# First layer's node update, its norm and the second layer's projection as one stage that hands on tile by tile

### What does this kernel compute?

```python
def layer_norm(x, w, b):
    mu = jnp.mean(x, axis=-1, keepdims=True)
    var = jnp.mean(jnp.square(x - mu), axis=-1, keepdims=True)
    return (x - mu) * jax.lax.rsqrt(var + LN_EPS) * w + b

def gatv2_layer(x, Ws, bs, Wd, bd, attn, src, dst):
    hs = (x @ Ws + bs).reshape(N, H, HD)
    hd = (x @ Wd + bd).reshape(N, H, HD)
    hs_e = hs[src]
    e = jax.nn.leaky_relu(hs_e + hd[dst], SLOPE)
    logits = jnp.einsum('ehd,hd->eh', e, attn)
    m = jax.ops.segment_max(logits, dst, num_segments=N)
    ex = jnp.exp(logits - m[dst])
    s = jax.ops.segment_sum(ex, dst, num_segments=N)
    alpha = ex / s[dst]
    out = jax.ops.segment_sum(alpha[..., None] * hs_e, dst, num_segments=N)
    return jax.nn.elu(out).reshape(N, DM)
h = x
for l in range(L):      # L = 2, N = 1250, DM = 768, H = 8
    h_new = gatv2_layer(h, Wsrc[l], bsrc[l], Wdst[l], bdst[l], attn[l], src, dst)
    h = layer_norm(h_new + h, ln_w[l], ln_b[l])
return layer_norm(h, on_w, on_b)
```

### What does the change do?

The three stages become one, `Mid`, in one block. The norm is computed per tile (VectorE sums in the update's second instruction, ScalarE squares with an accumulator, GpSimd takes the reciprocal root by Newton steps, VectorE applies it in two instructions). VectorE runs the update up to two tiles ahead of the projection (`MID_LEAD`); per tile it issues the head products of tile t+3, the update of t+2, the handling of the `Wd` product of t, the norm of t+1, and the handling of the `Ws` product of t. TensorE keeps its order: `Wd` product of t, transposes of t+1, `Ws` product of t; the transposes now wait for that tile's norm. The weights are loaded at the stage's start. The root's code is moved out of the later head stage to a function, `root`.

```diff
--- before.py
+++ after.py
@@ -1375,67 +1375,256 @@
             add(NG - 1, (NG - 1) % R)
 
 
-def node_update(nc, K, l, A):
+class Mid:
+
+
+    def __init__(self, nc, K, A, ctx):
...
+        self.weights_in = [sem(f"weights_in{i}") for i in range(2)]
+        self.Wd, self.Ws = sb("Wd", [P, KC, DM]), sb("Ws", [P, KC, DM])
+        self.brow = sb("brow", [P, 2, DM])
+        self.arow = sb("arow", [P, DM])
+        self.hT = sb("hT", [P, 2, KC, P])
+        self.row = sb("row", [P, 2, 2, HW])
+        self.prod = sb("prod", [P, DM])
+        self.rest = sb("rest", [P, ROW])
+        self.rs = sb("rs", [P, NT, H])
+        self.total, self.less, self.ssq, self.r, self.t = (sb(n, [P, NT]) for n in ("total", "less", "ssq", "r", "t"))
+        self.m = Arena(K.lg[:, :, :].rearrange("p g x -> p (g x)")).take([P, 2, DM])
+        self.acc4 = K.acc[:, :, :].rearrange("p t (a n) -> p t a n", a=2)
+        self.psT = ctx.enter_context(nc.psum_tensor("mid_psT", [P, 2, 512], F32))
+        self.psP = [ctx.enter_context(nc.psum_tensor(f"mid_psP{i}", [P, 2, 512], F32)) for i in range(2)]
+
+    def sync(self, sp):
+        K, A = self.K, self.A
+        sp.dma_start(K.lnw[:, :], bcast(A["L0_gnn_ln_w"][0], P)).then_inc(self.norm_rows_in, 16)
+        sp.dma_start(K.lnb[:, :], bcast(A["L0_gnn_ln_b"][0], P)).then_inc(self.norm_rows_in, 16)
+        for i, (w, dram) in enumerate(((self.Wd, "L0_gnn_Wdst"), (self.Ws, "L0_gnn_Wsrc"))):
+            sp.dma_start(w[:, :, :], A[dram][1].rearrange("(k p) n -> p k n", p=P)).then_inc(self.weights_in[i], 16)
+            if i == 0:
+                sp.dma_start(self.brow[:, 1, :], bcast(A["L0_gnn_bdst"][1], P)).then_inc(self.rows_in, 16)
+                sp.dma_start(self.arow[:, :], bcast(A["L0_gnn_attn"][1].rearrange("h d -> (h d)"), P))\
+                  .then_inc(self.rows_in, 16)
+        sp.dma_start(self.brow[:, 0, :], bcast(A["L0_gnn_bsrc"][1], P)).then_inc(self.rows_in, 16)
+        for t in range(NT):
+
+            sp.wait_ge(self.row_made, 2 * t + 2)
+            sp.dma_start(K.hs_tab[t * P:(t + 1) * P, :], self.row[:, 0, :, :].rearrange("p a n -> p (a n)"))\
+              .then_inc(self.table_out, 16)
+        sp.wait_ge(self.table_out, 16 * NT)
+
+    def gpsimd(self, pool):
+        step = Chain(pool, self.polished)
+        for t in range(NT):
+
+            pool.wait_ge(self.squares_made, t + 1)
+            root(pool, step, self.ssq[:, t:t + 1], self.r[:, t:t + 1], self.t[:, t:t + 1])
+            pool.sem_inc(self.roots_made, 1)
+
+    def pe(self, pe):
+        K = self.K
+
+        def turn(t):
+            pe.wait_ge(self.normalised, t + 1)
+            if t >= 1:
+
+                pe.wait_ge(self.hT_made, t)
+            for k in range(KC):
+                last = pe.transpose(self.psT[:, k // 3, (k % 3) * P:(k % 3 + 1) * P], K.h[:, t, k * P:(k + 1) * P],
+                                    K.ident[:, :])
+            last.then_inc(self.turned, 1)
+
+        def project(t, i, s, W):
+            if t == 0:
+
+                pe.wait_ge(self.weights_in[i], 16)
+            if t >= 1:
+
+                pe.wait_ge(self.row_made, 2 * (t - 1) + i + 1)
+            for n in range(2):
+                for k in range(KC):
+                    last = pe.matmul(self.psP[s][:, n, 0:HALF], self.hT[:, t % 2, k, :], W[:, k, n * HALF:(n + 1) * HALF],
+                                     start=(k == 0), stop=(k == KC - 1))
+            last.then_inc(self.proj_made, 1)
+
+        turn(0)
+        for t in range(NT):
+            pe.wait_ge(self.hT_made, t + 1)
+            project(t, 0, 1, self.Wd)
+            if t + 1 < NT:
+                turn(t + 1)
+            project(t, 1, 0, self.Ws)
+
+    def act(self, act):
+        K = self.K
+
+        def low(t):
+
+            act.wait_ge(self.out_made, t + 1)
+            m = self.m[:, t % 2, :].rearrange("p (a n) -> p a n", a=2)
+            act.activation(m, self.acc4[:, t, :, 0:HALF], ACT.Relu, scale=-1.0).then_inc(self.low_made, 1)
+            act.wait_ge(self.low_made, t + 1)
+            act.activation(m, m, ACT.Exp, scale=-1.0).then_inc(self.exp_made, 1)
+
+        def square(t):
+
+            act.wait_ge(self.mean_made, t + 1)
+            act.activation(self.acc4[:, t, :, 0:HALF], K.h[:, t, :].rearrange("p (a n) -> p a n", a=2), ACT.Square,
+                           bias=self.less[:, t:t + 1], accum_out=self.ssq[:, t:t + 1]).then_inc(self.squares_made, 1)
+
+        def take_h(t):
+            act.wait_ge(self.turned, t + 1)
+            if t >= 2:
+
+                act.wait_ge(self.proj_made, 2 * (t - 1))
+            act.activation(self.hT[:, t % 2, :, :].rearrange("p (a k) n -> p a (k n)", a=2), self.psT[:, :, 0:3 * P],
+                           ACT.Copy).then_inc(self.hT_made, 1)
+
+        for t in range(MID_LEAD + 1):
+            low(t)
+            if t >= 1:
+                square(t - 1)
+            if t == MID_LEAD - 1:
+                take_h(0)
+        for t in range(NT):
+            if t + MID_LEAD + 1 < NT:
+                low(t + MID_LEAD + 1)
+            if t + MID_LEAD < NT:
+                square(t + MID_LEAD)
+            if t + 1 < NT:
+                take_h(t + 1)
+
+    def dve(self, dve):
+        K = self.K
+        step = Chain(dve, self.stepped)
+
+        def mean_of_heads(t):
+            for a in range(2):
+                o = self.acc4[:, t, a, 0:HALF].rearrange("p (h d) -> p h d", d=HD)
+                r = self.rs[:, t, a * HH:(a + 1) * HH].rearrange("p (h d) -> p h d", d=1).broadcast_to([P, HH, HD])
+                last = dve.tensor_tensor(o, o, r, ALU.mult)
+            last.then_inc(self.out_made, 1)
+
+        def update(t):
+            o = self.acc4[:, t, :, 0:HALF]
+            h = K.h[:, t, :].rearrange("p (a n) -> p a n", a=2)
+            dve.wait_ge(self.exp_made, t + 1)
+            step(dve.scalar_tensor_tensor(out=o, in0=o, scalar=0.0,
+                                          in1=self.m[:, t % 2, :].rearrange("p (a n) -> p a n", a=2),
+                                          op0=ALU.max, op1=ALU.add))
+            step(dve.scalar_tensor_tensor(out=h, in0=o, scalar=-1.0, in1=h, op0=ALU.add, op1=ALU.add,
+                                          accum_out=self.total[:, t:t + 1]))
+            dve.tensor_scalar(self.less[:, t:t + 1], self.total[:, t:t + 1], -1.0 / DM, None, ALU.mult)\
+               .then_inc(self.mean_made, 1)
+
+        def layer_norm(t):
+            dve.wait_ge(self.roots_made, t + 1)
+            h = K.h[:, t, :]
+            if t == 0:
+                dve.wait_ge(self.norm_rows_in, 32)
+            step(dve.scalar_tensor_tensor(out=h, in0=h, scalar=self.less[:, t:t + 1], in1=K.lnw[:, :],
+                                          op0=ALU.add, op1=ALU.mult))
+            dve.scalar_tensor_tensor(out=h, in0=h, scalar=self.r[:, t:t + 1], in1=K.lnb[:, :],
+                                     op0=ALU.mult, op1=ALU.add).then_inc(self.normalised, 1)
+
+        def take_row(t, i, s):
+
+            dve.wait_ge(self.proj_made, 2 * t + i + 1)
+            if s == 0 and t >= 1:
+
+                dve.wait_ge(self.table_out, 16 * t)
+            row, rest = self.row, self.rest
+            step(dve.tensor_tensor(row[:, s, :, 0:HALF], self.psP[s][:, :, 0:HALF],
+                                   self.brow[:, s, :].rearrange("p (a n) -> p a n", a=2), ALU.add))
+
+            step(dve.tensor_tensor(self.prod[:, :].rearrange("p (a n) -> p a n", a=2), row[:, s, :, 0:HALF],
+                                   self.arow[:, :].rearrange("p (a n) -> p a n", a=2), ALU.mult))
+            step(dve.tensor_reduce(rest[:, 0:H], self.prod[:, :].rearrange("p (h d) -> p h d", h=H), AX.X, ALU.add))
+            linear = dve.tensor_scalar(row[:, s, :, HALF:HW], rest[:, 0:H].rearrange("p (a h) -> p a h", a=2),
+                                       (1 + SLOPE) / 2, None, ALU.mult)
+            if s == 0:
+                linear.then_inc(self.row_made, 1)
+                return
+            step(linear)
+            full = row[:, 1, :, :].rearrange("p a n -> p (a n)")
+            step(dve.tensor_copy(K.hdp[:, t, 0, :], full))
+            step(dve.tensor_tensor(rest[:, :], full, K.hdp[:, t, 0, :], ALU.subtract))
+            step(dve.tensor_copy(K.hdp[:, t, 1, :], rest[:, :]))
+            step(dve.tensor_tensor(rest[:, :], rest[:, :], K.hdp[:, t, 1, :], ALU.subtract))
+            dve.tensor_copy(K.hdp[:, t, 2, :], rest[:, :]).then_inc(self.row_made, 1)
+
+        for a in range(2):
+            step(dve.tensor_scalar(self.rs[:, :, a * HH:(a + 1) * HH], self.acc4[:, :, a, HALF:HW], 1e-30, None, ALU.max))
+        step(dve.reciprocal(self.rs[:, :, :], self.rs[:, :, :]))
+        mean_of_heads(0)
+        for t in range(MID_LEAD):
+            mean_of_heads(t + 1)
+            update(t)
+            if t >= 1:
+                layer_norm(t - 1)
+        dve.wait_ge(self.rows_in, 48)
+        for t in range(NT):
+            if t + MID_LEAD + 1 < NT:
```

(133 more changed lines are left out.)

### What did one profiled run look like?

How to read it: one execution, slowest core, us unless ns; L and a number is a source line. 1 busy time by engine, 2 the same in 40 slices (tenths; PEclk the granted TensorE clock), 3 DMA queues, 4 the chain that set the end, 5 groups by cost and what they waited for, 6 DMA issues and landing times. The chain is left out here.

```text
span 2804.2 us, 49511 instructions
## 1 busy us (share of the span) xinstructions
PE 2434.8 (87%) x8580; PEld 1348.1 (48%) x8581; DVE 1820.5 (65%) x7091; ACT 1266.8 (45%) x4233; POOL 986.8 (35%) x1273
## 2 busy tenths in 40 slices
PE   4997999839992798999948996798799999999995
PEld 2554555425551464555524553454455555555552
DVE  5887999959998555999977997758322222222221
ACT  1006999928885002999947886630000000000000
POOL 0104666537771101666627775310011111111110
PEclk9999999969996899999978998898899999999997
DMA  4006888738883002888857886211642462244223
GB/s 151 21 29 208 267 267 264 222 108 306 304 301 103 29 29 101 263 266 262 264 164 270 305 306 203 68 61 52 229 138 46 135 206 45 45 133 129 45 45 78
DMA packets 136852, 453.28 MB, mean 162 GB/s; under 512 B 19825, under 2 KB 43794, under 8 KB 136702
## 3 DMA queue, kind: packets, MB, share of 16 engines
q0 software_dynamic: 69664, 328.90, 37.5%
q1 hardware_dynamic: 67122, 123.66, 13.5%
HBM read 418.18 MB, written 38.30 MB: 163 GB/s over the span
## 5 line engine op out<-in xcount | busy, mean ns | idle before, releaser
L949 POOL DMA_INDIRECT lg_hse<-hs_table,src_columns x368 | 353.4, 960 | 447.7 <-POOLq L806 304.0
L1047 PE MATMUL lg_ps<-hd_parts,lg_ohT 128*128 x2208 | 439.0, 329 | 50.8 <-ACT lg_ohT L1095 27.1
L1147 DVE CUSTOM_DVE_ANT_0 lg_tt<-lg_tt,lg_arow 128x96 f32<-128x96 f32 x2208 | 408.9, 247 | 0.0
L1047 PEld LDWEIGHTS lg_ps<-hd_parts,lg_ohT 128*128 128x128 bf16 x2208 | 209.0, 97 | 309.3 <-issue 190.4
L2459 ACT ACTIVATE h<-h 128x512 f32<-128x512 f32 x46 | 28.9, 629 | 705.1 <-DVE h L2494 705.1
L1051 PE MATMUL lg_ps<-lg_hse,ident 128*128 128x388 f32 x736 | 301.2, 491 | 0.0
L2380 PE MATMUL routed_psG<-expert_weights,h 128*128 x552 | 250.1, 603 | 11.2 <-issue 11.2
L1312 PE MATMUL ag_ps<-ag_msg,ag_oh 128*128 128x388 f32 x736 | 242.9, 493 | 11.9 <-ACT ag_msg L1327 11.9
L1312 PE MATMUL ag_ps<-expert_weights 128*128 128x388 f32 x736 | 242.8, 493 | 11.7 <-ACT expert_weights L1327 11.7
L2415 PE MATMUL routed_psY<-expert_weights,h 128*128 x736 | 246.6, 489 | 2.5 <-DVE h L2508 2.5
L2380 PE MATMUL routed_psU<-expert_weights,h 128*128 x552 | 244.5, 592 | 0.0
(11 more groups left out here) (404 smaller groups left out, 3967.8 us busy)
## 6 DMA issues: line engine op xcount, KB each, us to landing
lg_dstrow<-sorted_dst SPq DMA_DIRECT2D x184, 128.0 KB, 4.9
expert_weights<-in_L_ffn_Wu_dram SPq DMA_DIRECT2D x9, 1536.0 KB
expert_weights<-in_L_ffn_Wg_dram SPq DMA_DIRECT2D x9, 1536.0 KB
expert_weights<-in_L_ffn_Wd_dram SPq DMA_DIRECT2D x9, 1536.0 KB
hs_table<-proj_row SPq DMA_DIRECT2D x20, 388.0 KB, 2.3
lg_hse<-hs_table,src_columns POOLq DMA_INDIRECT x368, 5.2
Wd<-in_L_gnn_Wdst_dram SPq DMA_DIRECT2D x2, 2304.0 KB, 8.8
Ws<-in_L_gnn_Wsrc_dram SPq DMA_DIRECT2D x2, 2304.0 KB, 14.2
```

Source lines behind the costliest of these rows:

```text
L949: self.pool.indirect_dma_start(self.hse[:, k, j, :], None, self.K.hs_tab, bass.IndirectOffsetOnAxis(ap=self.K.srccol[:, 2 * n + j:2 * n + ...
L1047: last = pe.matmul(ps[q][j][:, a, 0:HW], ohT[:, k % ONEHOT_SLOTS, j * P:(j + 1) * P], K.hdp[:, bass.ds(b, 1), part_, a * HW:(a + 1) * HW], ...
L1147: last = dve.tensor_tensor_reduce(out=t4[:, x // HH, cols], in0=t4[:, x // HH, cols], in1=arow[:, x // HH % 2, cols], scale=1.0, scalar=0. ...
```

### How long did it take before?

| | |
|---|---|
| median of 3 runs | 2806.38 us (2802.47 to 2807.67) |
| profiled execution | 2805.93 us, span 2804.2 us |
| mean granted TensorE clock | 0.943 of full |
| PE busy | 2434.8 us (87%) |
| PEld busy | 1348.1 us (48%) |
| DVE busy | 1820.5 us (65%) |
| ACT busy | 1266.8 us (45%) |
| POOL busy | 986.8 us (35%) |

### What did the forecast say?

TensorE's order was taken to bound the second part, VectorE with ScalarE the first. 2806.4 us - 54 us (earlier start) + 114 us (nine tiles of 12.7 us) = about 2866 us, range 2848 to 2882 us.

### What happened to the run time?

New time over old: 1.0165, so slower.

| | before | after |
|---|---|---|
| median | 2805.54 us (2802.47 to 2807.67, 4 runs) | 2851.34 us (2851.19 to 2852.73, 4 runs) |
| profiled execution, span | 2805.93 us, 2804.2 us | 2851.26 us, 2849.5 us |
| PE busy | 2434.8 us | 2454.3 us |
| mean granted TensorE clock | 0.943 | 0.936 |

The ratio is 1.0165, 95% interval 1.0153 to 1.0177: the kernel became 45.8 us slower. The work is the same (8580 matmuls in both); PE is 19.5 us busier.

What follows compares the result with a forecast made beforehand.

Steps and rivals of the forecast that it cites:

- The early start: At the joined stage's beginning: the first projection starts near 874 us instead of 928.29 us, removing about 54 us.
- The pause: In each of nine tiles, TensorE idles 9.1 us before transposing tile t+1, waiting for its norm behind VectorE's handling.
- The clock behind the pause: After each pause, transposes and the next product run at half clock for a while, costing 3.1 us in all.
- GpSimd beside VectorE: In the joined stage: small GpSimd operations running beside VectorE may add 0.5 us.
- The way to the other side: No pauses: VectorE's 15.2 us a tile hides under TensorE's 16.1 us, leaving 2752 us; chance of faster 0.04.
- passing tile by tile costs by itself: The experiments' rival: VectorE's work with hand-offs to ScalarE and GpSimd does not fit under TensorE's 16.1 us a tile.

### Why was the prediction right, and where a term was too large?

The main cause: the joined stage made TensorE and VectorE wait for each other once a tile. TensorE transposes tile t+1 between the two products of tile t, and VectorE issued the norm of t+1 only behind its handling of the first product. TensorE stood still for 9.0 us nine times, 81.1 us, and ran at half clock for a while after each, another 20.6 us. That is 101.7 us, more than the 55.4 us that the earlier start gains; the difference is 46.3 us, and 45.8 us were measured. Moving the norm ahead of that handling, with the same work, took the kernel from 2851.34 us to 2755.04 us.

- **The early start** was put at 54 us, with the first projection near 874 us. It came at 872.87 us instead of 928.29 us, 55.4 us. With updates and norms one tile further ahead, where no pause is left, the kernel took 2748.89 us in one run, 57.0 us under the kernel before. Right as a sum; two of its parts were off and in part cancelled: the squares of the first tile start at 863.21 us where the parts give 865.6 us, and GpSimd's root took 3.9 us instead of 3 us. The stretch in which TensorE never idles in the kernel before is 163 us by its rows, not 161 us; the sum does not use it.
- **The pause** was put at 9.1 us in each of nine tiles, from 6.94 us of handling, two instructions of 0.96 us and the hops. It is 9.0 us. The two instructions took 1.01 and 1.02 us instead of 0.96 us; why is not shown, as the update's two instructions of the same operation and size took 0.95 and 0.96 us. Right. The Trainium skill, "PSUM — Partial Sum Buffer", section "Engine vs sequencer instructions", says that the queues of ScalarE, VectorE and GpSimd are strictly first in, first out; the trace agrees, since the root of the tile had been ready since 1050.8 us, a turn earlier, VectorE waited idle for 2.55 us ahead of the `Wd` handling, and the norm still began only at 1082.19 us, behind the handling's last cast.
- **The clock behind the pause** was put at 3.1 us a tile, from the start of the routed experts. It cost 20.6 / 9 = 2.3 us, so this term was too large: the transposes took 1.54 us as forecast, but the product behind them 9.2 to 9.9 us instead of 7.9 us, an extra of 1.3 to 2.0 us where 2.44 us was taken. In the place it was read from, a second pause of 2.66 us stood between transposes and product; here the product followed at once. That this makes the difference is not shown. That the long pause slows the matmuls behind it is shown by filling it with 24 matmuls: the clock of the stretch rose from 0.81 to 0.99, the product took 7.91 us, and the kernel 2834.61 us instead of 2851.34 us. The Trainium skill, "TensorE: Matmul & The Clock Gate", Part 1, says that half clock is the default state and that activity releases it to full; the trace agrees, with transposes at 1.54 us after a 9.0 us pause and at 0.87 us behind 24 matmuls and a pause of 1.27 us.
- **GpSimd beside VectorE** was given 0.5 us a tile. This is the second term that was too large: it cost VectorE nothing. Its three large instructions behind the product take 0.96, 0.96 and 0.95 us with GpSimd at work beside the first two, and the same in the kernel before, where GpSimd stands still.
- The sum was 12.7 us a tile, 114 us; measured are 11.3 us, 101.7 us. These 12 us, with 1.4 us more from the early start, are nearly all of the distance from 2866 us to 2851.34 us, which is inside the range of 2848 to 2882 us: slower by 1.6% where 2.1% was forecast.
- **The way to the other side**, that the pauses do not occur and 2752 us result, did not come in this kernel, but its arithmetic was sound: VectorE's work was put at 15.2 us a tile, under TensorE's 16.1 us, and in the kernel with updates and norms one tile further ahead it fills 15.0 us of a turn of 16.13 us. That kernel took 2748.89 us.
- That passing tile by tile costs by itself is refuted: leaving VectorE as it was and letting TensorE transpose behind both products gave 2777.08 us in one run, 18.8 us a tile instead of 27.7 us on average.

What the runs leave open: why the slow product behind a pause shrinks from 9.92 us in the first turn to 9.22 us in the ninth, with pauses of the same length, and why filling the pauses shortened the nine turns by 18.9 us and the kernel by 16.7 us. Most of the rest is lost behind the changed stage, where the code is the same and the time differs by up to 3.8 us from kernel to kernel.

### What carries over to other kernels?

When stages are joined tile by tile, write down for each engine the order of its queue over one tile, and look for a step that TensorE waits for standing behind one that itself waits for TensorE's last product: the ring's length, not any engine's busy time, is then the time of a tile. VectorE was busy for half of the stage and was still what TensorE waited for. Issue first what another engine needs next, or give the producer one tile more of lead; a change of one constant, by which updates and norms run three tiles ahead instead of two, was worth 102 us here.

### What did the runs show of the hardware?

GpSimd's operations on 128x1, 0.19 us each, stretched to 0.7 to 0.9 us when they met a VectorE instruction that reads two SBUF operands, and VectorE did not slow down: its instruction took 0.96 us, as it does at 1068.59 us with GpSimd idle. GpSimd's and VectorE's lines in the timeline of after:

```profile
1076.13 0.19 POOL L1598 TENSOR_SCALAR mid_t<-mid_t 128x1 f32<-128x1 f32 x1
1076.40 0.93 POOL L1599 TENSOR_TENSOR mid_r<-mid_r,mid_t 128x1 f32<-128x1 f32 x1
```
```profile
1076.32 0.96 DVE L1551 TENSOR_TENSOR mid_prod<-mid_row,mid_arow 128x768 f32<-128x768 f32 x1
1077.32 0.95 DVE L1553 TENSOR_REDUCE mid_rest<-mid_prod 128x8 f32<-128x768 f32 x1
```

GpSimd's operation, begun at 1076.40 us, ends with VectorE's at about 1077.3 us. The Trainium skill, "SBUF — State Buffer", section "SBUF: two separate sides", says that these two engines share one pair of ports as an exclusive lock, which a VectorE instruction with two SBUF inputs takes against a GpSimd operation that reads SBUF, and that whoever comes second is blocked for the whole instruction; the trace agrees for GpSimd. Beside large operations of GpSimd VectorE lost as well: in the kernel before, seven multiplications by the norm's weight next to six additions of 128x768 on GpSimd took 14.24 us, 2.03 us each, where the same instruction took 0.96 us once GpSimd had ended:

```profile
902.62 14.24 DVE L245 TENSOR_TENSOR h<-h,ln_w 128x768 f32<-128x768 f32 x7 [0.64 <-ACT h L281]
...
919.37 0.96 DVE L245 TENSOR_TENSOR h<-h,ln_w 128x768 f32<-128x768 f32 x1
```
```profile
903.66 14.86 POOL L300 TENSOR_TENSOR h<-h,ln_b 128x768 f32<-128x768 f32 x6 [60.26 <-DVE h L245]
```
